# Position sums of two attention layers: one product of 128 output rows, or four of 32 rows

### Which function is being tuned?

```python
attn = jnp.einsum('bqd,bkd->bqk', q * scale, k)
Rh = _rel_lookup(rel_pos_h, H)          # [query row, key row, channel]
Rw = _rel_lookup(rel_pos_w, W)
r_q = q.reshape(B * nh, H, W, hd)
rel_h = jnp.einsum('bhwc,hkc->bhwk', r_q, Rh)
rel_w = jnp.einsum('bhwc,wkc->bhwk', r_q, Rw)
attn = (attn.reshape(B * nh, H, W, H, W) + rel_h[:, :, :, :, None] + rel_w[:, :, :, None, :])
attn = jax.nn.softmax(attn.reshape(B * nh, H * W, H * W), axis=-1)
```

```python
def rel_weights(rh, rw, n):
    o = np.zeros((QH, 2, HD, n, QH, 2, RR), np.float32)
    idx = np.arange(n)[:, None] - np.arange(n)[None, :] + n - 1
    for j in range(QH):
        for axis, table in enumerate((rh, rw)):
            o[j, axis, :, :, j, axis, 0:n] = table[idx].transpose(2, 0, 1)
    return o.reshape(128, -1)
```

### Which lines change?

Each product of 128 output rows becomes four, for the output rows 0 to 31, 32 to 63, 64 to 95 and 96 to 127. Each takes the 32 weight columns of its rows, all 128 weight rows, and the same 48 moved columns. The order is: four products of an image row, then the next image row.

```diff
                     for k in range(8):
                         at = 8 * half + k
-                        last = pe.matmul(o[:, :, k, :], rwt[:, at % l.rel, :], qi[:, :, at, :],
-                                         start=k == 0, stop=True, skip_group_check=True)
+                        for j in range(QH):
+                            r = slice(32 * j, 32 * j + 32)
+                            last = pe.matmul(o[r, :, k, :], rwt[:, at % l.rel, r], qi[:, :, at, :],
+                                             start=k == 0, stop=True, skip_group_check=True)
                     last.then_inc(*q.adds("rel_mm"))
                     yield
```

### Where does the old version spend its time?

The page is one execution under the profiler, slowest core; times in us unless marked ns, Lnnn a source line. Parts: engine busy times, 40 slices in busy tenths (PEclk is TensorE's granted clock), DMA queues, the critical chain, the costliest instruction groups (busy, mean ns, idle before and its releaser), DMA issues.

```text
span 1690.8 us, 33646 instructions
## 1 busy us (share of the span) xinstructions
PE 1556.5 (92%) x14470; PEld 1203.1 (71%) x14470; DVE 769.3 (46%) x1918; ACT 531.1 (31%) x820; POOL 152.6 (9%) x189
## 2 busy tenths in 40 slices
PE   6989999999999999999899999998999999899898
PEld 4667767777777777777777679985666666666566
DVE  4243435433455343445544434224644553564553
ACT  1223232233232323332232331113443343343342
POOL 1000001000001000000022201031120020000000
PEclk9799999999999999999999999999999899899999
DMA  9500000000000000000000336750000000000000
GB/s 287 234 2 1 1 1 1 2 2 1 1 1 2 2 2 1 1 2 1 2 20 17 126 98 193 204 156 12 1 20 10 1 20 1 10 1 1 10 1 10
DMA packets 28694, 61.72 MB, mean 37 GB/s; under 512 B 4473, under 2 KB 20828, under 8 KB 26915
## 3 DMA queue, kind: packets, MB, share of 16 engines
q1 hardware_dynamic: 19860, 49.45, 9.3%
q0 software_dynamic: 3072, 6.30, 1.3%
q10 hardware_dynamic: 5616, 3.84, 0.7%
HBM read 37.74 MB, written 21.82 MB: 35 GB/s over the span
## 4 chain that ended last, share of the span: by engine, by line
PE 77%; DVE 14%; ACT 4%; issue 2%; SPq 1%; DMA 1%; POOL 0%; ACTq 0%; DVEq 0%; POOLq 0%
PE ps L542 65%; DVE neg L1670 7%; PE ps L770 3%; ACT ring L1162 2%; PE ps L659 2%; PE ps L717 2%; PE ps L614 1%; DVE neg L1668 1%; PE ps L602 1%; PE ps L573 1%; PE ps L985 1%; DVE neg L1667 1%; DVE qm L1683 1%; DVE att L1579 1%; DVE moms L1733 1%
## 5 line engine op out<-in xcount | busy, mean ns | idle before, releaser
L1162 ACT ACTIVATE ring<-ps 128x1024 f32<-128x1024 f32 (+1 forms) x240 | 232.9, 981 | 363.3 <-PE ps L542 304.0
L1670 DVE TENSOR_REDUCE neg<-ps 128x4 f32<-128x1024 f32 x192 | 234.8, 1224 | 227.8 <-PE ps L542 227.8
L542 PE MATMUL ps<-kz,qt 32*128 32x256 f32 x1152 | 161.7, 405 | 28.2 <-DVE neg L1670 12.9
L542 PE MATMUL ps<-qm,kz 32*128 32x256 f32 x1152 | 160.4, 404 | 2.1 <-ACT ring L1162 1.1
L542 PEld LDWEIGHTS ps<-kz,qt 32*128 32x128 f32 x1152 | 90.6, 186 | 66.6 <-DVE neg L1670 31.4
L542 PE MATMUL ps<-ident 128*128 128x256 f32 x392 | 123.1, 411 | 10.5 <-DMA lw<-in_lw 9.9
L1441 POOL TENSOR_TENSOR rstds<-ves,nhalf 128x2 f32<-128x2 f32 x56 | 39.5, 705 | 1027.1 <-DVE ves L1740 1027.1
L542 PE MATMUL ps<-rw,relt 32*128 32x256 f32 (+1 forms) x864 | 119.1, 376 | 0.7 <-ACT xt L1205 0.7
L542 PE MATMUL ps<-ring,v 128*32 128x256 f32 (+1 forms) x1536 | 102.2, 376 | 7.0 <-ACT ring L1162 7.0
L542 PEld LDWEIGHTS ps<-qm,kz 32*128 32x128 f32 x1152 | 89.3, 186 | 22.0 <-issue 11.2
L542 PE MATMUL ps<-xt,lw 97*128 97x256 f32 x416 | 100.9, 394 | 3.5 <-DVE xp L1781 1.4
(11 more groups left out here) (285 smaller groups left out, 2720.0 us busy)
## 6 DMA issues: line engine op xcount, KB each, us to landing
rw<-in_moe SPq DMA_DIRECT2D x39, 384.0 KB, 3.7
rows_by_expert<-late SPq DMA_DIRECT2D x8, 1536.0 KB, 21.5
rw<-rows_by_expert SPq DMA_DIRECT2D x39, 96.0 KB, 3.0
rows_by_expert<-zone ACTq DMA_DIRECT2D x39, 96.0 KB, 3.7
lw<-in_moe SPq DMA_DIRECT2D x1, 1920.0 KB
out<-xall SPq DMA_DIRECT2D x4, 384.0 KB, 2.6
lw<-in_lw SPq DMA_DIRECT2D x2, 720.0 KB
fc<-in_fc SPq DMA_DIRECT2D x2, 576.0 KB
```

The lines of the kernel that those rows point to most:

```text
L542: return pe.matmul(o, w, m, start=start, stop=stop)
L1162: act.activation(dst, src, ACT.Exp).then_inc(*q.adds("exp_done"))
L1670: ins = dve.tensor_reduce(at, ps[:, b:b + 2, :].rearrange("p j (f k) -> p j f k", f=2), AX.X, ALU.max, negate=True)
```

### What were the times without the change?

| | |
|---|---|
| median of 3 runs | 1695.72 us (1690.93 to 1696.3) |
| span of the profiled execution | 1690.8 us |
| TensorE, matmuls (PE) | 1556.5 us busy, 92% |
| TensorE, weight loads (PEld) | 1203.1 us busy, 71% |
| VectorE (DVE) | 769.3 us busy, 46% |
| ScalarE (ACT) | 531.1 us busy, 31% |
| GpSimd (POOL) | 152.6 us busy, 9% |
| instructions | 33646, of them 14470 matmuls and as many weight loads |
| chain that ended last, by engine | PE 77%, DVE 14%, ACT 4%, issue 2% |
| line L770 on that chain | 3% |
| weight loads of L770 | 512, 62.2 us busy between 20 and 915 us |

### What did the forecast say?

TensorE was taken to bound the stretch with the position products. 32 groups at 0.20 us less give 6.4 us, less about 1 us for group ends and waits; it wrote 1695.7 - 5.7 = 1690 us, range 1680 to 1703.

### Did it help?

Faster: a run takes 1.4% less time than it did.

| | before | after |
|---|---|---|
| median | 1695.73 us (4 runs, 1690.93 to 1696.3) | 1669.93 us (4 runs, 1663.46 to 1673.73) |
| ratio | | 0.9856, 95% interval 0.9821 to 0.989 |
| span of the profiled execution | 1690.8 us | 1661.7 us |

A forecast was written before the change was run, and what follows sets the result against it.

The forecast's parts named there:

- Where the change acts: Position-product groups, 800 to 915 us: TensorE is the chain of waits; 32 groups put about 55 us on the path.
- nothing else moves: Rest of the kernel: no arithmetic and no copy behind the changed products changes, so all other times stay.
- The price of a small record: Position products: 23.8 ns a record, read off value products; a group takes 1.52 us in place of 1.72.
- The reason under the price: Small value products, four in turn for other output rows: their 23.8 ns spacing speaks against no overlap at all.
- The rest: Group ends and DVE waits that take over: about 1 us off the 6.4 us gain.
- The other side: Position groups: the short burst doesn't hold, 30 ns a record, group 1.92 us, kernel 1702 us; slower by over 0.3%: 0.20.
- Products that don't overlap: Small position products, each with its own load and drain: would cost far more, no size given; held unlikely.

### Why the forecast had the right side and missed the size

The forecast is taken step by step.

**Where the change acts.** It said that TensorE is the chain of waits around the position products and that all 32 groups of position products lie on it. That held: 26.9 us taken out of the groups and their filling products came back as 25.8 us of the kernel's median, and two other forms lay above the changed kernel by what their groups lay above its groups: the same products strip by strip by 50 us (groups 51 us), two products of 64 rows by 9.2 us (groups 8.5 us). It also said that nothing else moves. Past the first 140 us that held in the traces, where every stretch between two groups kept its length within 0.1 us.

**The price of a small record.** This is the step that failed. The forecast took 23.8 ns a record from the value products with 32 weight columns, so 0.20 us less a group. Measured is 0.82 us a group in place of 1.72, 12.8 ns a record and 0.90 us less. The 0.38 us that it divided by 16 ran from the first weight load of those records to the first load of the next ones. The loads run one round ahead, so this time also held the last round of the products before, which stream 256 columns. By the matmul starts of the same rows, 66.11 and 66.33 us, 16 records took 0.22 us, 13.8 ns each; 64 of them are 0.88 us, and 32 groups then save 27 us. The number was in the trace before; it was read from the row of the weight loads, which runs ahead and is held up, not from the row of the matmuls. The right side owed little to this price: four records break even with a wide one at 26.9 ns each (1.72 us over 64), close to the 23.8 ns, and the 30 ns that the forecast named as the way to a slower kernel came from the same row of loads. The sum had a slip besides: 6.4 us less about 1 are 5.4, not 5.7.

**The reason under the price.** The forecast spoke of four products in turn, and of whether they overlap, without saying how many at once. The main cause of the 25.8 us is this (a record is one of the two matmuls of an fp32 product): the four 32-row products of one image row run at the same time, each in a strip of its own, and each with a quarter of the weight columns to load. Before, one record of 128 columns could start every 112 ns, and this was the load of its 128 weight columns: with 16 moved columns instead of 48 the spacing stayed at 112 ns. With 64 columns in each of two strips it was 59 ns. With 32 in each of four it is 42.5 ns, and then the 48 moved columns set it: with 16 of them it fell to 32 to 34 ns. That the strips run together, and that it isn't just a small product being cheap, is shown by two runs. With the same 64 products ordered strip by strip a group takes 2.42 us, not 0.82, and the kernel 1720.05 us, 1.5% slower than with the wide product. With one strip alone a group takes 0.80 us, as long as all four.

The slopes fit each other: from 64 to 128 weight columns 53 ns more, 0.83 ns a column. The Trainium skill, "TensorE: Matmul & The Clock Gate", section "LDWEIGHTS (loading the stationary operand)", gives the time of a load as the number of weight columns over 1.2, in ns, whatever the number of rows. That is, as an estimate from the page, 107 ns for 128 columns and 53 for 64. The measured spacings of 112 and 59 ns agree but for 5 to 6 ns more in both. The Trainium skill, "TensorEngine Tiling (Array Packing)", section "Key Properties", says that tiles of the array can load and multiply in parallel; the trace agrees, with four strips in 0.82 us and one in 0.80.

**The rest.** The forecast took off about 1 us for a group's end and for waits that take over. The change from wide products to strips costs more than that: the filling product ahead of a group holds 0.63 us in place of 0.50 between two halves, and summed over the 32 groups it is 18.6 us in place of 15.2, 3.4 us given back. In the changed kernel a group's first load starts 0.01 us before its first matmul, in the kernel before 0.21 us: over the change of form the loads don't run ahead. The way back costs as much: 0.14 us from a group's last start to a wide product, 0.02 us to value products in strips of 32 rows, and with two products of 64 rows 0.15 us to either. The Trainium skill, "TensorEngine Tiling (Array Packing)", section "Key Properties", also says that the engine drains when the tiling mode changes; the trace agrees, with about 0.1 us for each change. VectorE's waits didn't take over anything: its wait for these sums fell from 73.7 to 46.3 us.

**The other side.** The strongest way to a slower kernel was that a long burst runs at 30 ns a record, 1702 us. It runs at 12.8 ns over all 64, and the matmuls of a group have no wait of their own; only the first load has, 0.33 us while the filling product streams. Products that don't overlap, which the forecast held to be spoken against by the spacing, are what the order strip by strip gives, for the most part: the matmuls follow each other at 42.5 ns a record in one strip, with the loads hidden, and the kernel takes 1720.05 us.

### What carries over to other kernels?

Where a product has few moved columns beside 128 weight columns, ask what its weight load costs: here 112 ns for 48 moved columns. If the weights are block diagonal or the output can be cut by rows, try four products for four different strips, one after another in the program: here the four needed no more than the longer of one strip's load and stream. The same products ordered strip by strip were slower than the wide product. Keep products in strips of the same height next to each other, as each change from or to the full width cost about 0.1 us. To price such records from a trace, take the starts of the matmuls of a whole group up to the next group's, not those of the loads, which run ahead and wait.

### What did the runs show of the hardware?

- Four times as many instructions for the position sums need less time when they go to four strips in turn: in the changed kernel the matmul records of four strips start 6 to 7 ns apart, each with its own load, and the next round starts 42.5 ns after the last.
- Within one strip the next load runs under the matmul in progress: 42.5 ns from record to record with only the first of the four products, where load (27 ns at 0.83 ns a weight column) and stream (40 ns for 48 moved columns, by the 216 ns between rounds of value products with 256) would add up to 67. The Trainium skill, "TensorE: Matmul & The Clock Gate", section "Part 3: Packing small matmuls — row/col tiling", says that a load overlaps with matmuls in flight only where the row group differs. All these loads and matmuls use all 128 rows, so in this form the measurement says otherwise. The same section also names loads into a background weight buffer, which are pulled ahead of matmuls in flight; the 42.5 ns would fit that, and no run here shows which it is.
- A change between products of 128 weight columns and products in strips of 32 rows costs about 0.1 us: in the changed kernel 0.14 us pass from a group's last start to a wide product and 0.02 us to other products in such strips.
- Less work was slower once. The kernel before with a third of the moved columns took 1718.16 us in a single execution, beside a median of 1697.08 us of the kernel before on the same chip, with the groups no shorter and a granted clock of 0.97 in place of 1.00 between 100 and 900 us. Just what drew the clock down was not tried; the changed kernel with the same 16 moved columns kept 1.00.
